# A tile pipeline whose loop body is doubled to eight tiles, with VectorE's statistics of h moved one step on

**Profiler page.** The page is one execution under the profiler, slowest core; times in us unless marked ns, Lnnn a source line. Parts: engine busy times, 40 slices in busy tenths (PEclk is TensorE's granted clock), DMA queues, the critical chain, the costliest instruction groups (busy, mean ns, idle before and its releaser), DMA issues.

```text
span 287.5 us, 12299 instructions
## 1 busy us (share of the span) xinstructions
PE 270.5 (94%) x4530; PEld 236.7 (82%) x4530; DVE 238.6 (83%) x717; ACT 185.6 (65%) x456; POOL 183.4 (64%) x233
## 2 busy tenths in 40 slices
PE   7887979999999999999999999999999999999783
PEld 7576767788888888888888898888888888888672
DVE  0458678899999999899998999899999999899763
ACT  2154487676677666677776677676677777677530
POOL 1544356577776777667777777667777777765332
PEclk9999999999999999999999999999999999999999
DMA  7942222021223232222212222223222200000101
GB/s 240 384 169 75 75 78 70 6 71 56 87 72 96 95 93 93 96 91 91 91 46 83 72 73 91 91 91 91 91 91 93 89 26 22 22 9 19 35 21 55
DMA packets 11553, 24.01 MB, mean 84 GB/s; under 512 B 1340, under 2 KB 7038, under 8 KB 11518
## 3 DMA queue, kind: packets, MB, share of 16 engines
q1 hardware_dynamic: 10032, 22.02, 22.7%
q10 hardware_dynamic: 1486, 1.51, 1.6%
HBM read 19.34 MB, written 4.19 MB: 82 GB/s over the span
## 4 chain that ended last, share of the span: by engine, by line
PE 85%; DVE 7%; issue 3%; ACT 3%; POOL 0%; DVEq 0%; ACTq 0%; POOLq 0%
PE banks L672 49%; PE banks L678 11%; PE banks L796 11%; PE banks L784 7%; PE banks L807 2%; PE banks L684 2%; PE banks L702 1%; ACT qk L379 1%; DVE w_lo L441 1%; ACT q_mask L404 1%; DVE qk_n L591 1%; DVE h1T_lo L530 0%; DVE banks L585 0%; DVE w_both L484 0%; DVE pT_lo L508 0%
## 5 line engine op out<-in xcount | busy, mean ns | idle before, releaser
L243 POOL TENSOR_TENSOR h_rs<-eps_t,minus_half 128x1 f32<-128x1 f32 x32 | 17.6, 550 | 73.3 <-DVE eps_t L549 73.3
L672 PE MATMUL banks<-w_hi,hT_hi 128*128 128x512 f32 (+1 forms) x128 | 48.3, 377 | 2.2 <-DVE hT_lo L515 0.9
L267 POOL TENSOR_TENSOR by_cos<-qk,const 128x512 f32<-128x512 f32 x32 | 41.7, 1304 | 11.8 <-ACT qk L379 11.7
L379 ACT ACTIVATE qk<-banks 128x512 f32<-128x512 f32 x32 | 19.2, 600 | 42.9 <-PE banks L672 42.9
L231 POOL TENSOR_TENSOR pair_sum<-x_in 128x512 f32<-128x512 f32 x32 | 41.7, 1303 | 5.2 <-DMA x_in<-x 5.2
L411 ACT ACTIVATE e<-banks 128x1024 f32<-128x1024 f32 x32 | 32.9, 1027 | 18.1 <-PE banks L784 18.1
L672 PE MATMUL banks<-w_hi,hT_lo 128*128 128x512 f32 (+1 forms) x128 | 43.0, 336 | 0.0
L672 PE MATMUL banks<-w_lo,hT_hi 128*128 128x512 f32 (+1 forms) x128 | 43.0, 336 | 0.0
L796 PEld LDWEIGHTS banks<-v_one,e 64*64 64x64 f32 x2048 | 32.8, 134 | 5.6 <-issue 5.4
L796 PE MATMUL banks<-v_one,e 64*64 64x17 f32 x2048 | 36.1, 208 | 0.4 <-issue 0.2
L672 PEld LDWEIGHTS banks<-w_hi,hT_hi 128*128 128x128 f32 x128 | 24.1, 188 | 6.4 <-issue 2.1
(11 more groups left out here) (89 smaller groups left out, 785.5 us busy)
## 6 DMA issues: line engine op xcount, KB each, us to landing
x_in<-x SPq DMA_DIRECT2D x32, 512.0 KB, 3.5
out<-y SPq DMA_DIRECT2D x32, 128.0 KB, 1.7
w_raw<-w_qkv SPq DMA_DIRECT2D x1, 512.0 KB, 4.5
dft_sb<-dft ACTq DMA_DIRECT2D x1, 384.0 KB, 3.1
w_raw<-w_tok ACTq DMA_DIRECT2D x1, 256.0 KB, 4.7
w_raw<-w_qkv SPq DMA_DIRECT2D x1, 256.0 KB, 5.9
w_freq<-w_re ACTq DMA_DIRECT2D x1, 256.0 KB, 8.4
w_raw<-w_o SPq DMA_DIRECT2D x1, 256.0 KB, 8.6
```

The source lines that it names most:

```text
L267: nc.gpsimd.tensor_tensor(by_cos[:, m % PAIR].rearrange("p (h d) -> p h d", d=HD), qk[:, m % PAIR].rearrange("p (h d) -> p h d", d=HD), ro ...
L672: mm = nc.tensor.matmul(ps, a[:, c, :], w[:, c, first:first + width], start=(c == 0 and k == 0), stop=(c == C - 1 and k == 2))
```

**Old kernel.**

- time, median of 3 runs: 289.11 us (288.93 to 289.79)
- profiled execution, its own time: 289.05 us
- its span: 287.5 us
- granted TensorE clock: 0.998
- TensorE matmul busy: 270.5 us (94%)
- VectorE busy: 238.6 us (83%)
- ScalarE busy: 185.6 us (65%)
- GpSimd busy: 183.4 us (64%)
- chain that ended last: TensorE 85%, VectorE 7%, issue 3%, ScalarE 3%

**Computes.**

```python
# x (64, 256, 256); layernorm without gain or bias; T = 64, D = 256, 16 heads of 16
def tok(x, W, b):                      # average of 4 frames, Fourier features of the position, dense
    out = x.reshape(B, 64, 4, 256).sum(2) / 4
    return einsum('bmi,oi->bmo', concat([out, ff], -1), W) + b
def attn(x, Wqkv, Wo, bo):
    q, k, v = split(x @ Wqkv, 3)       # heads; rope on q and k
    q = q / sqrt(sum(q * q, -1) + 1e-06)
    k = k / sqrt(sum(k * k, -1) + 1e-06)
    a = softmax(einsum('bthd,bshd->bhts', q, k) / sqrt(16))
    return einsum('bhts,bshd->bthd', a, v) @ Wo + bo
def ffn(x, w_re, w_im, bias):          # a product with a complex matrix between fft and ifft
    return real(ifft(einsum('bnd,do->bno', fft(x), complex(w_re, w_im)))) + bias
h = tok(x, W, b)
h = h + attn(layernorm(h), Wqkv, Wo, bo)
h = h + ffn(layernorm(h), w_re, w_im, bias)
```

**Change tried.** The loop's body holds eight steps instead of four (`ROUND = 2 * RING`) and is gone through twice instead of four times; it still covers steps 10 to 25, and the rings stay at four tiles. In VectorE's list `h_statistics` moves from `at(0)`, behind `embed(0)`, to `at(-1)`, behind `pT_low` and ahead of `mixed`: the statistics of a tile are taken in the step after the one in which its h is made, and `h_moments` and `qk_epsilon` stay where they were.

```diff
--- before.py
+++ after.py
@@ -154,7 +154,8 @@
         START = -MAX_AHEAD
         END = tiles - MIN_AHEAD
         FIRST = RING - MIN_AHEAD
-        LAST = FIRST + (tiles - MAX_AHEAD - FIRST) // RING * RING
+        ROUND = 2 * RING
+        LAST = FIRST + (tiles - MAX_AHEAD - FIRST) // ROUND * ROUND
 
         def run(eng, order):
 
@@ -166,8 +167,8 @@
 
             for j in range(START, FIRST):
                 step(j, j)
-            with eng.Fori(FIRST, LAST - RING + 1, RING) as j:
-                for u in range(RING):
+            with eng.Fori(FIRST, LAST - ROUND + 1, ROUND) as j:
+                for u in range(ROUND):
                     step(j + u, FIRST + u)
             for j in range(LAST, END):
                 step(j, j)
@@ -643,6 +644,7 @@
                 at(-1, rope_sine)
                 at(0, qk_centred)
                 at(0, pT_low)
+                at(-1, h_statistics)
                 at(-6, mixed)
                 at(-5, g_statistics)
                 at(-4, o_weight_low)
@@ -653,7 +655,6 @@
                 at(0, qk_weight_low)
                 at(-5, h1T_low)
                 at(-5, g_variance)
-                at(0, h_statistics)
                 at(-1, v_weight_low)
                 at(-1, rotated)
                 at(-1, square_sums)
```

**Predicted.** The prediction took TensorE to set the pace at 7.79 us a step. From 289.11 us it took 0.44 for two jumps back and nothing for the statistics, giving 288.67; it predicted 288.6 us, range 287.7 to 289.7.

**After the run.** New time over old: 1.0385, so slower.

The changed kernel takes 299.92 us (median of 4 runs, 299.40 to 301.81) against 289.22 us; the ratio is 1.0385 with a 95% interval of 1.035 to 1.0419. The profiled execution took 299.40 us with a span of 296.0 us (before: 289.05 and 287.5). So of its 10.35 us, 8.5 lie inside the span, and 1.85 in what the time has beyond it (3.40 against 1.55).

The account below looks back on a forecast made before the run.

Parts of the forecast that it names:

- a jump back at 0.22 us: TensorE at the loop's end: three jumps cost 0.66 us, 0.22 each; two of them go, 0.44 us less.
- the sum: Whole kernel: 289.11 us less 0.44 for two jumps, nothing for the moved statistics, giving 288.67 us.
- The rival inside the longer body: Smaller way to slower: a stall inside the eight-step body, returning the 0.44 us; slower by over 0.3% had 0.13 in all.
- slower 0.13: Whole kernel: the chance given to a time more than 0.3% slower than before.
- Its chief way to slower: TensorE's scores wait for later y: 0.1 us in some 26 steps, 291.3 us; slower had 0.13 in all.
- cost nothing in a steady step: VectorE ahead of y: statistics fill 0.26 us idle before h, h at most 0.08 us later; counted as nothing.
- some tenths of a us at most: First steps and remaining jump: VectorE's reserve may soften them by some tenths of a us; faster by over 0.3% had 0.22.

**Why the prediction was wrong.**

**The main cause, which the prediction got wrong.** It priced a jump back at 0.22 us, from three jumps of the four-step body, and carried that price over to the eight-step body. That step failed. At the one jump back of the eight-step body TensorE stood still for 3.90 and 2.11 us in the trace, with nothing else that it waited for, where the three old jumps cost 0.66 together. The two steps around the jump took 24.51 us instead of 15.58, 8.93 us lost in one place. That TensorE waited there for instructions, since the longer body had to be loaded again, is an inference. Three observations carry it. In the second round the changed kernel loaded 10 packets of instructions on the first instruction queue, and the old one none in its last two rounds. With eight steps in TensorE's loop alone and seven of the eight head pairs of its attention product left out, nothing was loaded in the second round, and the two steps around the same jump took only 0.24 us more than two others, and so did those where only the other engines jumped. With no loop at all, nearly as much code was loaded and the kernel took 288.17 us, a ratio of 0.9952 to the kernel before. As an estimate of the sizes, the profile counts 4530 matmuls and as many weight loads for 32 tiles, 283 a step, so without the waits four steps are about 1,132 instructions and eight about 2,264; the eight steps with less code, at 2738 matmuls for 32 tiles, had about 1,370. From 151 to 214 us the first instruction queue moved nothing with the bodies of about 1,132 and 1,370, and 10 packets with that of about 2,264.

**The clock made it dearer.** While TensorE stood still the granted clock fell to 0.50, and was back at 1.00 only behind 162 us. The products and transposes of that step took 3.05 us longer, part of the 8.93. The prediction had no term for a clock; the kernel before ran at 0.998 in the mean.

**VectorE stalled by itself.** The prediction spoke of TensorE's jump only. With TensorE's loop left at four steps and the others at eight, VectorE stood still for 3.03 us at its jump, it had only about 0.3 us of idle time a step to hide that, and the kernel took 293.57 us, 1.52% more than before. With TensorE's loop alone doubled it took 298.78 us, 3.06% more. The two overlap in the changed kernel.

**The loop's way out was not in the sum.** The step across it took 7.79 us before, like any other, and takes 8.91 with the longer body, 1.12 us more.

**The rival inside the longer body was half seen.** The prediction named a stall in the body "as costly as a jump, which would only return the 0.44 us", and gave slower 0.13. It allowed for a cost of the longer body, but placed it inside the body and took its size from the four-step body, which loaded nothing in its last two rounds; what came stood at the jump. Its chief way to slower, scores of TensorE that wait for VectorE's y of the same step, did not happen: with the statistics alone moved the steps kept their 7.79 us and the ratio was 1.0006 (0.9974 to 1.0039).

**The statistics.** That they would cost nothing in a steady step held: they took the idle time in front of h (0.26 us) and gave it back as 0.32 us of waiting for ScalarE. In the first steps, where the prediction saw some tenths of a us at most, they gained 1.06 us by themselves, of which a longer stall in step 30 (1.01 us against 0.34) took most back.

**Outside the span.** The time beyond the span was 1.6 us with four-step bodies everywhere, 1.8 with TensorE's doubled, 2.4 with only the others' doubled, 3.4 to 3.7 in the changed kernel, and 2.4 to 4.6 in the four runs with the loop alone doubled. The kernel without a loop, all 41 steps straight code, had 2.0 to 2.3, so length of code alone doesn't explain it. What does stays open.

**What to carry to other kernels.**

A price of a jump back holds for the body it was read from: 0.22 us with four steps here, and 6.01 us of standing still with eight. When a loop body is made longer, look at the instruction queues in the later rounds: from 151 to 214 us they were silent with the four-step body and moved 10 and 4 packets with the eight-step one. Where a longer body is loaded again like this, the choice is between the short loop and straight code, which took a ratio of 0.9952 here where the long loop took 1.0385. A stall of TensorE was also paid a second time here, in the clock after it: it fell to 0.50 with the stall of 3.90 us, and behind waits of 2.03 and 0.47 us for VectorE when only the other engines' loops were doubled; after pauses of 1.01 and 1.14 us elsewhere it stayed at 1.00.

**What was unexpected of the hardware.**

Straight code was loaded beside the work: the kernel without a loop moved 36 packets on the first instruction queue, 9 of them from 151 to 214 us, and its steps from 66.52 to 206.87 us took 7.78 to 7.88 us. Its time was 0.9952 (0.9921 to 0.9983) of the kernel's before.

VectorE's code is short, 717 counted instructions for 32 tiles or about 180 in eight steps without the waits, and it stood still all the same, for 3.03 us, when its loop had eight steps. The second instruction queue, which took 20 packets with the loops of the engines other than TensorE doubled and 12 with TensorE's alone, 8 KB each, is theirs by that; that VectorE's own body was among what was loaded again is likely, but the queue doesn't show it by engine.

The step of 7.79 us is not set by TensorE's own work alone, as the prediction had it. With 56 matmuls fewer in each step (seven of eight head pairs of the attention product left out), TensorE still needed 7.79 us from 157.67 to 165.46 us, and in the step at 134.08 us it waited 0.84 us for the low part of hT, which VectorE makes from ScalarE's high part. So some chain through the other engines takes 7.79 us as well. In the full kernel TensorE pauses only 0.03 us a step; that its attention product there just fills the gap, and which jobs the chain runs through, is an inference that no run tested.
